# A smaller weight table in three groups of three blocks, and half a chunk of tile 0 between the groups' aggregation

## The chip, the cores and the metric

The kernel runs on one core of a Trainium2 chip. Times are device microseconds (us) of that core. The engines are called PE (TensorE: its matmuls; PEld are its weight loads), DVE (VectorE), ACT (ScalarE), POOL (GpSimd) and SP (SyncE, which here only starts DMA transfers). Lower is better.

## The reference

`x` holds 128 samples of 32 channels with 512 features. A small network turns an embedding of each sample into attention over K = 8 experts, mixes eight 32x32 weight matrices (and biases) by it, and applies the mix to the sample's channels. The result goes through a 512x512 layer with a LoRA mixture of 8 experts of rank 16, weighted by a sparsemax router, and is added to `x`:

```python
h = gelu(embedding @ W0 + b0);  h = gelu(h @ W1 + b1)
att = softmax(h @ W2 + b2)
agg_w = einsum('bk,koi->boi', att, weight[..., 0])     # the aggregation
agg_b = att @ bias_k
y = einsum('boi,bih->boh', agg_w, x) + agg_b[:, :, None]
base = y @ W_base.T + b_base
w = sparsemax(y @ W_router.T + b_router)
expert = einsum('bser,bse,ero->bso', einsum('bsd,edr->bser', y, lora_A), w, lora_B)
return x + base + expert
```

## The kernel before, in words

The 4096 rows (sample and channel) are 32 tiles of 128 rows, four samples each. All engines run programs written out by hand and joined by semaphores; nothing is planned at run time, so the order of each engine's work is the order of its code.

**Steady part.** For each tile PE first multiplies `x` by the block diagonal mixing matrix `mixm` of the tile (`mix(t)`, L620, four chunks of 128 features, eight instructions) and later multiplies the result by the projection (`project(t, ...)`, L635, 48 instructions) and by LoRA's second factor (`lora_half`, L646). The products are made precise by splitting each operand into a high and a low part, which ACT and DVE do. POOL adds the residual.

**Preamble.** This is the part that the change touches. PE computes the small network (L586, L589, L592). DVE forms the logits (L434, L436), signs and splits the weight table (L439 `wk_signed`, L441 `wk_terms`), then the attention in high and low parts (L444, L449, L451). PE transposes the attention (L598), DVE copies it out of PSUM (L454, `attT`). Then PE aggregates: nine matmuls at L602, each with a weight block of 32 rows by 128 columns of `wk_terms` as the stationary operand and 32 rows of `attT` as the moving one. Block n of the table yields 128 of the 1024 matrix entries of all 128 samples; the ninth block is the bias.

The table has 96 rows: three groups of 32, at rows 0, 32 and 64. Each holds the same kind of four terms times eight experts, for different blocks. In the kernel before, group 0 has blocks 0 to 3, group 1 has 4 to 7, and group 2 has the bias block and three blocks of zeros that nothing reads. The results go to `ps_agg`, whose blocks 0 to 3 are one PSUM bank and 4 to 7 another, and to `ps_abias` in a third bank.

**What waits for it.** After the last of the nine (`agg_mm`), ACT (L356) and DVE (L464) each copy eight pieces from `ps_agg` into `mixm` for the first eight tiles. PE's `mix(1)` waits for both (`mixm_act`, `mixm_dve`). After the copies, ACT copies `v0` (L380), splits `proj_hi` of chunk 3 (L325) and makes `y_hi` (L321); DVE copies the bias (L474).

**What fills PE meanwhile.** Tile 0 goes another way round: its `x` is multiplied by the projection first (`first_tile(c, h)`, L579, for chunk c and half h of the columns; each is one matmul that runs as two instructions), and mixed afterwards (L660). There are eight such half chunks. Before the change the order on PE is: (0,0), logits, (0,1), (1,0), (1,1), transpose, (2,0), nine aggregation matmuls, (2,1), (3,0), (3,1), two column sums (L616, which wait for POOL's `proj_sum`, L289, which waits for DVE's `proj_sum_b`, L457), `mix(1)`. On SP's queue the order is conditioning, projection chunk 0, the weight table, chunk 1, constants, chunks 2 and 3, and then tiles.

Of the kernel before, what the change touches and what calls it, by code (L numbers as in the profile page):

```python
# [13 lines left out]
P = 128  # L14
CH = 32
# [4 lines left out]
def adaln_ffn_program(nc: bass.Bass, x, cond, wk, proj, b_row, lora_b, consts, out):  # L20
# [8 lines left out]
    K = CH // TERMS  # L29
# [7 lines left out]
    NG = CH // OG  # L37
# [15 lines left out]
    with ctx:  # L53
# [3 lines left out]
        def sem(name):  # L57
            return ctx.enter_context(nc.semaphore(name))
# [45 lines left out]
        at = 0  # L104
# [7 lines left out]
        at = 0  # L112
# [10 lines left out]
        def ps_out(t):  # L123
            b = 2 * (t % BUFS)
            return ps_o_all[:, b:b + 2, :]
# [3 lines left out]
        def ps_half(t, h):  # L129
            return ps_out(t)[:, h, SMALL * (1 - h):SMALL * (1 - h) + HALF]  # L130
# [38 lines left out]
        ps_attT, ps_abias = ps_y_all[0:ROWS, 1, 128:128 + B], ps_y_all[:, 0, 256:256 + B]  # L169
# [4 lines left out]
        ps_agg = ps_o_all[:, 4:6, :].rearrange("p c (g b) -> p (c g) b", b=B)  # L174
# [6 lines left out]
        h0_mm, h0_done, h1_mm, h1_done, lg_mm = (sem(n) for n in ("h0_mm", "h0_done", "h1_mm", "h1_done", "lg_mm"))  # L181
        soft, exp_done, att_done = sem("soft"), sem("exp_done"), sem("att_done")
        att_mm, attT_done, abias_mm, abias_done = (sem(n) for n in ("att_mm", "attT_done", "abias_mm", "abias_done"))
        agg_mm, mixm_zeroed, mixm_act, mixm_dve = (sem(n) for n in ("agg_mm", "mixm_zeroed", "mixm_act", "mixm_dve"))
        agg_act, agg_dve = sem("agg_act"), sem("agg_dve")
        proj_hi_done = [sem(f"proj_hi_done{c}") for c in range(C)]
        csum_mm, wk_split = sem("csum_mm"), sem("wk_split")
# [379 lines left out]
        def _(pe):  # L567
# [7 lines left out]
            def first_tile(c, h):  # L575

                if h == 0:
                    pe.wait_ge(proj_in[c], 16)
                mm = nc.tensor.matmul(ps_out(0)[:, h, 0:HALF], proj_raw[:, c, 2 * HALF:], proj_raw[:, c, h * HALF:(h + 1) * HALF],  # L579
                                      start=(c == 0), stop=(c == C - 1), skip_group_check=True)  # L580
                if c == C - 1:
                    mm.then_inc(v0_mm, 1)
# [14 lines left out]
            pe.wait_ge(const_in, 16)  # L597
            nc.tensor.transpose(ps_attT, att[:, :, :, :].bitcast(F32).rearrange("p g n k -> p (g n k)"), ident).then_inc(att_mm, 1)  # L598
            first_tile(2, 0)
            def aggregate(n, ps):  # L600
                q, at = slice(n // 4 * CH, n // 4 * CH + CH), n % 4 * P
                return nc.tensor.matmul(ps, wk_terms[q, at:at + P], attT[q, :], start=True, stop=True)  # L602

            pe.wait_ge(attT_done, 1)
            pe.wait_ge(wk_split, 2)
            aggregate(NG, ps_abias).then_inc(abias_mm, 1)
            for n in range(NG):
                mm = aggregate(n, ps_agg[:, n, :])
            mm.then_inc(agg_mm, 1)
            first_tile(2, 1)  # L610
            for h in range(2):
                first_tile(3, h)
            pe.wait_ge(ones_set, 1)
            for h in range(2):
                pe.wait_ge(proj_sum_done, h + 1)
                mm = nc.tensor.matmul(ps_csum[:, h, :], ones[:, :], proj_sum[:, h, :], start=True, stop=True)  # L616
# [42 lines left out]
            for h in range(2):  # L659
                mm = nc.tensor.matmul(ps_half(0, h), mixm[:, 0, :], v0[:, h, :], start=True, stop=True,  # L660
                                      skip_group_check=True)
# [3 lines left out]
            for t in range(1, LAST - 1):  # L665
# [9 lines left out]
                at = FIRST_TRANSPOSE_AT if t == 1 else TRANSPOSE_AT  # L675
# [101 lines left out]
```

## Time and profile before

| | |
|---|---|
| median of 3 runs | 180.72 us (180.27 to 180.83) |
| profiled execution | 180.53 us, span 178.6 us |
| PE busy | 174.6 us, 98% of the span |
| DVE, ACT, POOL busy | 109.9, 84.1, 96.9 us |
| PE's share of the chain that ended last | 96% |

A row of a timeline gives the start in us, the duration in us, engine, line, operation, output and inputs, shapes, and how many instructions were merged into it; in brackets stands how long the engine was idle before and what ended it. PE's matmuls overlap in their pipeline: their ends are modelled, so the distance between starts is what one costs.

### The profile page before, as it was taken

How to read it: one execution, taken by the hardware profiler on the slowest of the kernel's cores; microseconds unless marked ns; L12 is line 12 of the kernel's file. 1: busy time of each engine (PE TensorE's matmuls, PEld its weight loads, DVE VectorE, ACT ScalarE, POOL GpSimd, SP SyncE). 2: the span in 40 equal slices, each digit the busy share in tenths (PEclk: the TensorE clock that was granted, in tenths of full speed). 3: DMA queues.
4: the chain of work that ended last, by engine and by line, in shares of the span. 5: the costliest groups of instructions: out<-in, count | busy, mean ns of one | idle time of the engine just before them, and what ended most of it. 6: DMA issues, size and time to landing. Idle time of an engine off the chain costs nothing.

```text
span 178.6 us, 3421 instructions
## 1 busy us (share of the span) xinstructions
PE 174.6 (98%) x1244; PEld 169.8 (95%) x1244; DVE 109.9 (62%) x387; ACT 84.1 (47%) x181; POOL 96.9 (54%) x85
## 2 busy tenths in 40 slices
PE   8999999999999999999999999999999999999993
PEld 5569999999999999999999999999999999999992
DVE  0785997675666555566655555665555566655583
ACT  4778366666454335534533454454345535433410
POOL 8279995435555444455544445555444455546460
PEclk9999999999999999999999999999999999999999
DMA  5992023344334224443433344343234534220205
GB/s 188 343 354 106 4 82 113 86 138 132 117 133 124 85 83 127 132 126 125 124 89 100 101 136 132 117 132 111 94 80 135 133 118 134 73 77 10 108 4 176
DMA packets 18704, 21.36 MB, mean 120 GB/s; under 512 B 8992, under 2 KB 9888, under 8 KB 18688
## 3 DMA queue, kind: packets, MB, share of 16 engines
q1 hardware_dynamic: 10624, 19.16, 32.7%
q10 hardware_dynamic: 8064, 1.99, 5.3%
q8 instruction: 10, 0.16, 0.5%
q14 instruction: 6, 0.05, 0.1%
HBM read 10.98 MB, written 8.39 MB: 108 GB/s over the span
## 4 chain that ended last, share of the span: by engine, by line
PE 96%; DVE 2%; DVEq 0%; issue 0%
PE ps_o L635 60%; PE ps_y L620 15%; PE ps_o L646 12%; PE ps_o L702 2%; PE ps_o L579 2%; PE ps_o L573 2%; PE ps_o L660 1%; PE ps_o L616 1%; PE ps_o L708 0%; DVE wk_terms L441 0%; PE ps_y L589 0%; DVE xs L560 0%; PE ps_o L641 0%; PE ps_y L586 0%; DVE wk_signed L439 0%; PE ps_o L602 0%
## 5 line engine op out<-in xcount | busy, mean ns | idle before, releaser
L271 POOL TENSOR_TENSOR xs<-xs,ab_row 128x512 f32<-128x512 f32 x32 | 41.5, 1296 | 66.1 <-ACT ab_row L330 66.0
L635 PE MATMUL ps_o<-proj_hi,y_hi 128*128 128x324 f32 x240 | 57.7, 322 | 0.0
L635 PE MATMUL ps_o<-proj_hi,y_lo 128*128 128x324 f32 x240 | 55.3, 311 | 0.0
L635 PE MATMUL ps_o<-proj_lo,y_hi 128*128 128x324 f32 x240 | 55.1, 311 | 0.0
L520 DVE TENSOR_TENSOR xs<-ps_o,xs 128x512 f32<-128x512 f32 x30 | 20.7, 691 | 46.1 <-PE ps_o L646 46.0
L274 POOL TENSOR_TENSOR xs<-xs,b_base 128x512 f32<-128x512 f32 x32 | 41.7, 1304 | 4.6
L635 PEld LDWEIGHTS ps_o<-proj_hi,y_lo 128*128 128x128 f32 x240 | 40.5, 188 | 0.0
L635 PEld LDWEIGHTS ps_o<-proj_lo,y_hi 128*128 128x128 f32 x240 | 40.3, 188 | 0.0
L330 ACT ACTIVATE ab_row<-csum,abias 128x512 f32<-128x512 f32 x32 | 23.2, 726 | 34.4 <-issue 34.3
L635 PEld LDWEIGHTS ps_o<-proj_hi,y_hi 128*128 128x128 f32 x240 | 38.4, 189 | 0.0
L321 ACT CAST y_hi<-ps_y 128x512 fp32r<-128x512 f32 x31 | 18.2, 587 | 42.1 <-PE ps_y L620 42.1
L620 PE MATMUL ps_y<-mixm,xs 128*128 128x128 f32 x248 | 32.6, 274 | 0.0
L620 PEld LDWEIGHTS ps_y<-mixm,xs 128*128 128x128 f32 x248 | 31.3, 191 | 0.3 <-issue 0.2
L480 DVE TENSOR_TENSOR y_lo<-ps_y,y_hi 128x512 fp32r<-128x512 f32 x31 | 21.4, 691 | 0.8 <-ACT y_hi L321 0.8
L646 PE MATMUL ps_o<-lb_hi,gT_lo 128*128 128x256 f32 x62 | 17.4, 280 | 0.0
L646 PE MATMUL ps_o<-lb_hi,gT_hi 128*128 128x256 f32 x62 | 17.3, 279 | 0.0
L646 PE MATMUL ps_o<-lb_lo,gT_hi 128*128 128x256 f32 x62 | 17.3, 279 | 0.0
L348 ACT COPY gT<-gT_parts 128x256 uint16<-128x256 uint16 x27 | 13.2, 490 | 0.0
L646 PEld LDWEIGHTS ps_o<-lb_hi,gT_hi 128*128 128x128 f32 x62 | 11.6, 188 | 0.0
L646 PEld LDWEIGHTS ps_o<-lb_hi,gT_lo 128*128 128x128 f32 x62 | 11.6, 188 | 0.0
L646 PEld LDWEIGHTS ps_o<-lb_lo,gT_hi 128*128 128x128 f32 x62 | 11.6, 188 | 0.0
L341 ACT COPY g_parts<-g 128x256 uint16<-128x256 uint16 x27 | 10.8, 401 | 1.1 <-DVE g L513 1.1
(99 smaller groups left out, 159.3 us busy)
## 6 DMA issues: line engine op xcount, KB each, us to landing
xs<-x_in_dram SPq DMA_DIRECT2D x32, 256.0 KB, 3.0
out_dram<-xs SPq DMA_DIRECT2D x30, 256.0 KB, 2.0
proj_raw<-proj_dram SPq DMA_DIRECT2D x4, 388.0 KB, 5.1
gT_parts<-g_parts ACTq DMA_TRANSPOSE x27, 2.3
lb_raw<-lora_b_dram SPq DMA_DIRECT2D x1, 256.0 KB, 6.5
b_base<-b_row_dram SPq DMA_DIRECT2D x1, 256.0 KB, 7.0
cond_sb<-cond_dram SPq DMA_DIRECT2D x1, 206.0 KB, 2.4
wk_raw<-wk_dram SPq DMA_DIRECT2D x1, 192.0 KB, 4.4
```

Of the source, the lines that this page charges most:

```text
L271: nc.gpsimd.tensor_tensor(xs[:, t, :], xs[:, t, :], ab_row[:, t % 2, :], ALU.add).then_inc(x_ab_done, 1)
L274: nc.gpsimd.tensor_tensor(xs[:, t, :], xs[:, t, :], b_base[:, :], ALU.add).then_inc(x_sum_done, 1)
L321: nc.scalar.copy(y_hi[:, t % 2, :, :], ps_y(t % 2)).then_inc(y_hi_done, 1)
L330: nc.scalar.activation(ab_row[:, t % 2, :].rearrange("p (h n) -> p h n", h=2), csum_base, ACT.Copy, scale=abias[:, t, :]).then_inc(ab_row_ ...
L341: nc.scalar.copy(g_parts[:, p, :, :], g[:, p, :].bitcast(U16).rearrange("p (n h) -> p h n", h=2)).then_inc(parted, 1)
L348: nc.scalar.copy(gT[:, p, :].bitcast(U16).rearrange("p (n h) -> p h n", h=2), gT_parts[:, p, :, :]).then_inc(joined, 1)
L480: nc.vector.tensor_tensor(y_lo[:, t % 2, :, :], ps_y(t % 2), y_hi[:, t % 2, :, :].bitcast(F32), ALU.subtract).then_inc(y_lo_done, 1)
L520: nc.vector.tensor_tensor(xs[:, t, :].rearrange("p (h n) -> p h n", h=2), ps_base(t), xs[:, t, :].rearrange("p (h n) -> p h n", h=2), ALU. ...
L573: nc.tensor.matmul(ps_warm, one.broadcast_to([P, P]), one.broadcast_to([P, 2 * P]), start=True, stop=True)
L620: return nc.tensor.matmul(ps[:, c, :], xs[:, t, c * P:(c + 1) * P], mixm[:, t, :], start=True, stop=True)
L635: mm = nc.tensor.matmul(ps_half(t, h), a[:, t % 2, c, :], b[:, c, h, :], start=(m < 2), stop=(m >= 6 * C - 2), skip_group_check=True)
L646: mm = nc.tensor.matmul(ps_base(t)[:, h], a[:, t % 2, :], b[:, h * BH:(h + 1) * BH], start=False, stop=(n == 2), skip_group_check=True)
```

## The change

The table loses its padding and has three blocks in each group: 384 columns instead of 512. By places 0 to 8 it holds blocks 0, 1, 2 (group 0), 4, 5, 6 (group 1), and the bias, 3, 7 (group 2). The three matmuls of group 2 come first. Blocks 3 and 7 write into the two banks that groups 0 and 1 write as well, so `first_tile(2, 1)` and a wait for a new semaphore stand between the three and the other six.

```diff
-            def aggregate(n, ps):
-                q, at = slice(n // 4 * CH, n // 4 * CH + CH), n % 4 * P
+            def aggregate(place, ps):
+                q, at = slice(place // 3 * CH, place // 3 * CH + CH), place % 3 * P
                 return nc.tensor.matmul(ps, wk_terms[q, at:at + P], attT[q, :], start=True, stop=True)
 
             pe.wait_ge(attT_done, 1)
             pe.wait_ge(wk_split, 2)
-            aggregate(NG, ps_abias).then_inc(abias_mm, 1)
-            for n in range(NG):
-                mm = aggregate(n, ps_agg[:, n, :])
+            aggregate(7, ps_agg[:, 3, :])
+            aggregate(8, ps_agg[:, 7, :]).then_inc(agg_third_mm, 1)
+            aggregate(6, ps_abias).then_inc(abias_mm, 1)
+            first_tile(2, 1)
+            pe.wait_ge(agg_third_mm, 1)
+            for place, n in enumerate((0, 1, 2, 4, 5, 6)):
+                mm = aggregate(place, ps_agg[:, n, :])
             mm.then_inc(agg_mm, 1)
-            first_tile(2, 1)
             for h in range(2):
                 first_tile(3, h)
...
-    wk = np.concatenate([wk, np.zeros((K, 3 * 128), wk.dtype)], axis=1)
+    wk = wk.reshape(K, 9, 128)[:, [0, 1, 2, 4, 5, 6, 8, 3, 7]]
     wk = np.repeat(wk.reshape(K, 3, -1).transpose(1, 0, 2)[:, None], 32 // K, axis=1).reshape(96, -1)
```

## Rows read from the trace of the kernel before

**Rows 1.** The page: engine PE, granted clock and transfer rate by slices.
```profile
PE 174.6 (98%) x1244; PEld 169.8 (95%) x1244; DVE 109.9 (62%) x387; ACT 84.1 (47%) x181; POOL 96.9 (54%) x85
PEclk9999999999999999999999999999999999999999
GB/s 188 343 354 106 4 82 113 86 138 132 117 133 124 85 83 127 132 126 125 124 89 100 101 136 132 117 132 111 94 80 135 133 118 134 73 77 10 108 4 176
```

**Rows 2.** The chain that ended last, in order of time: start, us, what.
```profile
6.76 0.40 DVE wk_signed L439
...
13.06 0.89 PE ps_y L620 x8
```

**Rows 3.** Timeline of DVE, 6 to 13 us.
```profile
6.68 0.47 DVE L439 TENSOR_SCALAR wk_signed<-wk_raw,cond_sb 96x512 fp32r<-96x512 f32 x1
7.19 0.75 DVE L441 SCALAR_TENSOR_TENSOR wk_terms<-wk_raw,cond_sb,wk_signed 96x512 fp32r<-96x512 f32 x1
7.86 0.15 DVE L444 RECIPROCAL rsum<-esum 128x1 f32<-128x1 f32 x1
8.05 0.27 DVE L449 TENSOR_SCALAR att<-ps_y,rsum 128x48 fp32r<-128x48 f32 x1
8.35 0.27 DVE L451 SCALAR_TENSOR_TENSOR att<-ps_y,rsum,att 128x48 fp32r<-128x48 f32 x1
9.02 0.29 DVE L454 CAST attT<-ps_y 96x128 fp32r<-96x128 f32 x1 [0.41 <-PE ps_y L598]
9.52 0.83 DVE L457 TENSOR_TENSOR proj_sum_b<-proj_raw 128x648 f32<-128x648 f32 x1 [0.21 <-DMA proj_raw<-proj_dram]
10.39 2.26 DVE L464 COPY mixm<-ps_o 32x64 f32<-32x64 f32 x8
```

**Rows 4.** Timeline of ACT, 7 to 15 us.
```profile
7.26 0.19 ACT L370 ACTIVATION_READ_ACCUMULATOR ps_y<-lg,nmx 128x1 f32 x1
8.46 0.73 ACT L325 CAST proj_hi<-proj_raw 128x648 fp32r<-128x648 f32 x1 [0.39 <-DMA proj_raw<-proj_dram]
10.19 2.17 ACT L356 COPY mixm<-ps_o 32x64 f32<-32x64 f32 x8 [1.00 <-PE ps_o L602]
12.39 0.76 ACT L380 COPY v<-ps_o 128x324 f32<-128x324 f32 x2
13.03 0.75 ACT L325 CAST proj_hi<-proj_raw 128x648 fp32r<-128x648 f32 x1
13.98 0.58 ACT L321 CAST y_hi<-ps_y 128x512 fp32r<-128x512 f32 x1 [0.21 <-PE ps_y L620]
```

**Rows 5.** Timelines of PE in narrow windows between 9 and 13 us.
```profile
8.82 0.71 PE L579 MATMUL ps_o<-proj_raw 128*128 128x324 f32 x2
9.46 0.32 PE L602 MATMUL ps_y<-attT,wk_terms 32*128 32x128 f32 x1
9.74 0.39 PE L602 MATMUL ps_o<-attT,wk_terms 32*128 32x128 f32 x4
9.85 0.28 PE L602 MATMUL ps_o<-attT,wk_terms 32*128 32x128 f32 x2
10.06 0.54 PE L579 MATMUL ps_o<-proj_raw 128*128 128x324 f32 x1
10.44 0.44 PE L579 MATMUL ps_o<-proj_raw 128*128 128x324 f32 x1
...
12.89 0.27 PE L620 MATMUL ps_y<-mixm,xs 128*128 128x128 f32 x1
```

**Rows 6.** Timeline of PEld around `mix(1)`.
```profile
12.24 0.30 PEld L616 LDWEIGHTS ps_o<-proj_sum,ones 128*128 128x128 f32 x2 [0.25 <-POOL proj_sum L289]
12.72 0.19 PEld L620 LDWEIGHTS ps_y<-mixm,xs 128*128 128x128 f32 x1 [0.18 <-issue]
```

**Rows 7.** Timeline of POOL, the addition that the column sums wait for.
```profile
10.50 1.69 POOL L289 TENSOR_TENSOR proj_sum<-proj_sum,proj_sum_b 128x324 f32<-128x324 f32 x2 [0.93 <-DVE proj_sum_b L457]
```

**Rows 8.** The page: DMA issue of the weight table, KB, us to landing.
```profile
wk_raw<-wk_dram SPq DMA_DIRECT2D x1, 192.0 KB, 4.4
```

More of the change, by code:

```diff
@@ L183, in adaln_ffn_program @@
         att_mm, attT_done, abias_mm, abias_done = (sem(n) for n in ("att_mm", "attT_done", "abias_mm", "abias_done"))
-        agg_mm, mixm_zeroed, mixm_act, mixm_dve = (sem(n) for n in ("agg_mm", "mixm_zeroed", "mixm_act", "mixm_dve"))
+        agg_mm, agg_third_mm, mixm_zeroed, mixm_act, mixm_dve = (sem(n) for n in ("agg_mm", "agg_third_mm", "mixm_zeroed", "mixm_act", "mixm_dve"))
         agg_act, agg_dve = sem("agg_act"), sem("agg_dve")
```

## The prediction

> **What bounds the kernel now.** I read the busy shares first: PE is busy for 174.6 of 178.6 us, and its clock is granted in full in every slice [rows 1]. The chain that ended last then shows where PE is not alone. It leaves PE only in the preamble, at the logits, and runs over DVE through the weight table (`wk_signed`, `wk_terms`) to the attention; from `mix(1)` at 13.06 us it is PE's own work without a gap until the last microseconds [rows 2]. So the question is by how much the change moves the start of `mix(1)`. Whatever it moves there moves the end, and everything after it is unchanged work at 100% of PE.
>
> The timelines say what sets that start. The first matmul of `mix(1)` is at 12.89 us [rows 5]. Its weight load is at 12.72, and had been idle for 0.18 us [rows 6]. Three things end together there. DVE's eight copies end at 10.39 + 2.26 = 12.65 us [rows 3], 0.07 before that load. PE's own queue is full: an instruction of 324 columns has a pitch of 0.71 - 0.44 = 0.27 us [rows 5], and from 10.44 to 12.89 there are nine of them (five of tile 0 and four of the sums), 9 x 0.27 = 2.45. And the second column sum's load waited for POOL until 12.24 [rows 6], for an addition that ended at 10.50 + 1.69 = 12.19 [rows 7]. ACT's copies end at 12.36 [rows 4], 0.3 early. There is no slack to speak of on DVE or PE.
>
> **Part 1, the shorter table.** Two DVE instructions lose 128 of 512 columns. Their slopes come from the same kinds of instruction at 48 columns: for L439 (0.47 - 0.27) / 464 columns, x 128 = 0.06 us; for L441 (0.75 - 0.27) / 464 x 128 = 0.13 us [rows 3]. Together 0.19 us; a proportional saving (a quarter of 0.47 + 0.75) would be 0.31, no saving is the other end. I take 0.19, since both kinds have a fixed part in the rows. Is something else late next? The reciprocal (7.86) needs the exponential's sum, out at 7.26 + 0.19 = 7.45 [rows 4], so it can start at 7.67. The product (2,0) of tile 0 would start 0.19 earlier too, and its chunk had landed by 8.46, when ACT began on it [rows 4]; 8.82 - 0.19 = 8.63 is behind that. So `attT` is ready at 9.12 and the aggregation starts at 9.46 - 0.19 = 9.27 us.
>
> The transfer itself shrinks from 192 KB [rows 8] to 144. At the 343 to 354 GB/s of these slices [rows 1], what is queued behind it lands 0.14 us earlier. That helps `proj_sum_b`, which waited for chunk 3 until 9.52 [rows 3]: it can end at 10.21 instead of 10.35, and POOL's additions at 12.05. The column sums thus come out of the critical place, but only by 0.14 us.
>
> **Part 2, the aggregation in two batches.** This is where the change costs. How long the nine matmuls take is not their number but their depth. The bias block and the first matmuls of groups 0 and 1 all start by 9.48; each group works through its own queue, the third of a group starting at 9.74 and the fourth at 9.85, ending at 10.13 [rows 5]. So before, three groups ran side by side, four deep: 0.67 us from start to `agg_mm`. After, the three of group 2 run alone, three deep, and then groups 0 and 1 side by side, three deep. The depth is six, not four, and tile 0's half chunk stands between.
>
> Step by step, from the start of the aggregation:
> - group 2's third matmul starts 9.74 - 9.46 = 0.28 later;
> - the full array's product starts 10.06 - 9.85 = 0.21 after the last small one [rows 5];
> - its two instructions: 10.06, 10.44, and one pitch more, 10.71, so 0.65;
> - back to the small blocks: the product (2,0) started its second instruction at 8.82 + 0.27 = 9.09, its slot was over at 9.36 to 9.37, and the small ones began at 9.46: 0.09;
> - three deep again: 0.28 to the third start, and 10.13 - 9.85 = 0.28 to its end.
>
> The sum is 0.28 + 0.21 + 0.65 + 0.09 + 0.28 + 0.28 = 1.79 us, against 0.67: `agg_mm` comes 1.12 later, less the 0.19 of part 1, so 0.93 later, at 11.06 us.
>
> The wait for `agg_third_mm` itself costs nothing: the matmul that raises it ended about 0.6 us earlier, under the half chunk. Behind it on PE stand the six matmuls, which are what ACT and DVE wait for; the cover costs them its 0.65 us.
>
> At the two changes between 128-row and 32-row products, 0.09 and 0.21 us went by in the row; neither can be told from the wait for `attT` or from a load with certainty, so each new pair of changes is between 0 and 0.30. I take 0.30, from the two nearest rows. The Trainium skill speaks to this: TensorEngine Tiling (Array Packing), Key Properties, says that changing the tiling mode "drains the TensorE", while a change of tile within the mode does not. By that rule the change adds one more pair of drains, and the sum stays as it is; without it the pair would be free, and the total 0.3 less.
>
> **Who starts later.** ACT began its copies 0.06 after `agg_mm`, at 10.19 [rows 4]; now at 11.12, and ends them at 13.29. DVE did not wait for the aggregation before: it began at 10.39 because `proj_sum_b` ended at 10.35 [rows 3]. Now `proj_sum_b` ends at 10.21 and DVE waits until 11.11 and ends at 13.37, which is 0.72 later than 12.65. The load of `mix(1)` follows 0.07 behind, at 13.44, its matmul at 12.89 + 0.72 = 13.61.
>
> PE's own queue would be ready before: between 10.06 and 12.89 it has 0.65 - 0.10 = 0.55 us less to do (the half chunk is already done), and starts on it at 9.27 + 0.28 + 0.21 + 0.65 + 0.09 + 0.28 + 0.21 = 10.99. That gives 10.99 + 2.83 - 0.55 = 13.27. So even there PE is 0.38 late, and it then idles for some 0.34 us more, waiting for DVE.
>
> Is the delay eaten up behind `mix(1)`? ACT's `v0` would end at 13.15 + 0.93 = 14.08, and PE wants it at 13.61 + 0.89 = 14.50 [rows 2, 4]. ACT's cast of `proj_hi` would end at 13.78 + 0.93 = 14.71, and `y_hi` would be wanted at 13.98 + 0.72 = 14.70; the 0.21 us that ACT sat idle before `y_hi` [rows 4] are used up, and nothing is added. After that PE has no gap into which a delay could vanish.
>
> The sum for the profiled execution is 180.53 + 0.72 = 181.25 us. That execution lies 0.19 below the median of the runs, 180.72, so against the median I forecast 180.72 + 0.72 = 181.4 us, 0.4% slower.
>
> **The rivals.**
>
> A: half the price. The six matmuls slip in behind the half chunk without any gap and the first batch hands over without one (0.30 less), or the table's saving is the proportional 0.31 (0.12 less). For it: PE loads weights ahead elsewhere, and the 0.09 may be the wait for `attT`. Against: at 10.06 the full array visibly waited for the small ones. With both, 0.72 - 0.42 = 0.30: 181.0 us, which can't be told from no change.
>
> B, the other side: the aggregation is not what `mix(1)` waits for. If the six small matmuls run in their row groups while the half chunk is still in the array, the copies start on time. It decides from the point where `agg_mm` is out by 10.33, which lets DVE start at 10.39 as before: 1.06 us after the start of the aggregation instead of 1.79. Then PE starts 0.14 to 0.19 earlier, with the table and with POOL: 180.72 - 0.19 = 180.5 us. For it: groups 0, 1 and 2 do start side by side in the row. Against: these are all 32 rows deep, while the half chunk uses all 128.
>
> C: worse than the sum. Each change of shape costs a product's whole modelled tail, 0.44 - 0.27 = 0.17 us beyond its slot, in all places, and ACT's chain (copies, `v0`, `proj_hi`, `y_hi`), which has its slack used up, becomes the last: then the 0.93 of ACT and some 0.2 of tails reach PE, +1.1: 181.8 us.
>
> D: the edit does less than it says: if DVE's instructions don't get shorter, the chain starts at 9.46 again and the sum is 0.19 more, 181.6 us; it is in the forecast's own range.
>
> **How the numbers follow.** The forecast with D has 0.58, A 0.24, B 0.10, C 0.08. The forecast's own range, with D and A's saving one at a time, is 181.1 to 181.7. Medians of this kernel differ by up to 0.3% (0.54 us: 180.18 to 181.26) without meaning anything. The range for 8 in 10 reaches from 180.5 (B's value; half of B is left out) to 181.9 (C and the spread of the runs). Slower by over 0.3%: most of the forecast (0.50 of 0.58), whose value, 181.44, is only 0.18 above that bound, and all of C: 0.58. Faster by over 0.3%: the lower part of B and the scatter, 0.05. The rest, 0.37, is no difference to be seen.
>
> **What would show it.** In the profile after: the table's instructions at about 0.41 and 0.62 us; the aggregation starting at about 9.27; DVE's eight copies starting near 11.1 with an idle time of about 0.9 us released by L602; ACT's idle time before its copies up from 1.00 to about 1.9; `mix(1)` near 13.6 with PE idle before it for about 0.3, released by the DVE copies; and from there on the same chain 0.7 later. The forecast is wrong if the copies start before 10.6, or if `mix(1)` starts late and the end doesn't.

## The result, and the profile after

The kernel after takes 181.17 us (median of 11 runs, 180.9 to 181.5), the kernel before 180.72 us (11 runs, 180.27 to 180.84). The ratio is 1.0027, 95% interval 1.0019 to 1.0035: +0.45 us by the medians, where the prediction had +0.72. Two more sets taken with the experiments gave 1.0039 (1.0024 to 1.0053) and 1.0041 (1.0025 to 1.0056), which is +0.7 us; by their medians they are +0.78 and +0.44. (The ratios are taken over all runs and are not quotients of the medians.) All three say slower, by an amount around the bound of 0.3% that was set for "a difference to be seen".

The profiled execution of after took 180.9 us, its span 179.1. First the timeline of PE, from the transpose on (the counterpart of [rows 5]; L603, L621, L625 and L665 are before's L602, L616, L620 and L660):

```profile
8.29 0.31 PE L598 MATMUL ps_y<-const_sb,att 128*96 128x128 f32 x1 [0.32 <-DVE att L451]
8.44 0.71 PE L579 MATMUL ps_o<-proj_raw 128*128 128x324 f32 x2
9.08 0.43 PE L603 MATMUL ps_o<-attT,wk_terms 32*128 32x128 f32 x2
9.36 0.27 PE L603 MATMUL ps_y<-attT,wk_terms 32*128 32x128 f32 x1
9.55 0.81 PE L579 MATMUL ps_o<-proj_raw 128*128 128x324 f32 x2
10.29 0.56 PE L603 MATMUL ps_o<-attT,wk_terms 32*128 32x128 f32 x6
10.78 1.36 PE L579 MATMUL ps_o<-proj_raw 128*128 128x324 f32 x4
11.97 1.25 PE L621 MATMUL ps_o<-proj_sum,ones 128*128 128x324 f32 x4
13.28 1.13 PE L625 MATMUL ps_y<-mixm,xs 128*128 128x128 f32 x8
14.24 1.26 PE L665 MATMUL ps_o<-v,mixm 128*128 128x324 f32 x4
```

The small matmuls stand in two batches, with the half chunk at 9.55 between. The third of group 2 (the bias, at 9.36) is 0.28 us behind the first (the second matmul starts 0.16 to 0.17 after the first, the next 0.11 to 0.12 after that), the full array follows 0.19 later, and the six begin 0.74 after that.

The timeline of DVE (counterpart of [rows 3]):

```profile
6.13 0.16 DVE L434 TENSOR_TENSOR lg<-ps_y,cond_sb 128x8 f32<-128x8 f32 x1
6.40 0.41 DVE L439 TENSOR_SCALAR wk_signed<-wk_raw,cond_sb 96x384 fp32r<-96x384 f32 x1
6.84 0.61 DVE L441 SCALAR_TENSOR_TENSOR wk_terms<-wk_raw,cond_sb,wk_signed 96x384 fp32r<-96x384 f32 x1
7.46 0.16 DVE L444 RECIPROCAL rsum<-esum 128x1 f32<-128x1 f32 x1
8.64 0.29 DVE L454 CAST attT<-ps_y 96x128 fp32r<-96x128 f32 x1 [0.41 <-PE ps_y L598]
9.14 0.83 DVE L457 TENSOR_TENSOR proj_sum_b<-proj_raw 128x648 f32<-128x648 f32 x1 [0.22 <-DMA proj_raw<-proj_dram]
10.90 2.28 DVE L464 COPY mixm<-ps_o 32x64 f32<-32x64 f32 x8 [0.93 <-PE ps_o L603]
```

The two table instructions take 0.41 and 0.61 us, where 0.41 and 0.62 were predicted. The copies now wait 0.93 us for L603, where before they followed `proj_sum_b` without waiting. On ACT and on PE's weight loads (counterparts of [rows 4] and [rows 6]):

```profile
7.24 0.19 ACT L370 ACTIVATION_READ_ACCUMULATOR ps_y<-lg,nmx 128x1 f32 x1
10.90 2.19 ACT L356 COPY mixm<-ps_o 32x64 f32<-32x64 f32 x8 [2.06 <-PE ps_o L603]
13.25 0.97 PEld L625 LDWEIGHTS ps_y<-mixm,xs 128*128 128x128 f32 x8 [0.54 <-ACT mixm L356]
```

PE's loads stand idle for 0.54 us before `mix(1)`. The view names ACT's copies, which ended at 13.09; DVE's ended at 10.90 + 2.28 = 13.18, and the load came 0.07 behind those, as before.

Whether the rest of the kernel changed is seen in the busy times by stretches: columns are the stretch in us, its length, then busy time and instructions of PE, PEld, DVE, ACT and POOL, granted clock, DMA share and GB/s. The last stretch starts at tile 1's projection. After, and then before:

```profile
16.15:179.10 162.95, 160.01 (x1176) 159.71 (x1174) 100.58 (x361) 73.75 (x158) 85.27 (x68) 1.00 0.34 104
```

```profile
15.69:178.60 162.91, 160.01 (x1176) 159.71 (x1174) 101.50 (x362) 73.66 (x158) 86.30 (x69) 1.00 0.34 104
```

PE is busy for 160.01 us with 1176 matmuls in both. The two profiles differ ahead of that stretch, by 16.15 - 15.69 = 0.46 us.

### The profile page after: what moved, and what is told of

It reads as the page before. It is cut to its first block, busy times and chain, and to the rows that moved or that the text cites. A ratio compares the mean times of both kernels' runs of the same rounds, so it can differ in the third digit from the quotient of the medians.

```text
span 179.1 us, 3421 instructions
## 1 busy us (share of the span) xinstructions
PE 174.8 (98%) x1244; PEld 169.3 (95%) x1244; DVE 109.1 (61%) x387; ACT 84.2 (47%) x181; POOL 96.8 (54%) x85
## 4 chain that ended last, share of the span: by engine, by line
PE 96%; DVE 2%; issue 0%; ACT 0%; DVEq 0%; ACTq 0%
PE ps_o L640 60%; PE ps_y L625 16%; PE ps_o L651 12%; PE ps_o L707 2%; PE ps_o L579 2%; PE ps_o L573 2%; PE ps_o L665 1%; PE ps_o L621 1%; PE ps_o L603 0%; PE ps_o L713 0%; PE ps_y L586 0%; DVE wk_terms L441 0%; DVE xs L560 0%; PE ps_y L589 0%; PE ps_o L646 0%
## 5 line engine op out<-in xcount | busy, mean ns | idle before, releaser
L625 PE MATMUL ps_y<-mixm,xs 128*128 128x128 f32 x248 | 32.7, 275 | 0.1
L625 PEld LDWEIGHTS ps_y<-mixm,xs 128*128 128x128 f32 x248 | 31.2, 191 | 0.7 <-ACT mixm L356 0.5
```

The source lines that it names most:

```text
L625: return nc.tensor.matmul(ps[:, c, :], xs[:, t, c * P:(c + 1) * P], mixm[:, t, :], start=True, stop=True)
```

## The experiments

Two quantities separate the causes. **A** is the start of the aggregation (the first L602, or its like in the other kernels). **V** is the start of tile 0's mixing product (L660 or its like), which follows the first matmul of `mix(1)` by 0.89 us in before and by 0.96 in after. V - A holds what the order costs; A holds the table and whatever happens before it. The execution's time minus V is the unchanged rest. For before, next to [rows 5], the logits and V:

```profile
6.40 0.17 DVE L434 TENSOR_TENSOR lg<-ps_y,cond_sb 128x8 f32<-128x8 f32 x1
13.78 1.26 PE L660 MATMUL ps_o<-v,mixm 128*128 128x324 f32 x4
```

| kernel | A | V | V - A | time | time - V |
|---|---|---|---|---|---|
| before | 9.46 | 13.78 | 4.32 | 180.53 | 166.75 |
| after | 9.08 | 14.24 | 5.16 | 180.90 | 166.66 |
| x1, before again | 9.67 | 13.99 | 4.32 | 180.74 | 166.75 |
| x9, before a third time | 9.09 | 13.43 | 4.34 | 180.08 | 166.65 |
| x5, after again | 9.07 | 14.23 | 5.16 | 180.91 | 166.68 |
| x10, after a third time | 9.23 | 14.40 | 5.17 | 181.05 | 166.65 |
| x2, table only | 9.58 | 13.90 | 4.32 | 180.64 | 166.74 |
| x3, order only | 9.53 | 14.69 | 5.16 | 181.46 | 166.77 |
| x4, split, four deep | 9.37 | 14.30 | 4.93 | 181.12 | 166.82 |
| x6, no chunk between | 9.69 | 14.39 | 4.70 | 181.07 | 166.68 |
| x7, six first | 8.90 | 13.95 | 5.05 | 180.59 | 166.64 |
| x8, six copies | 8.92 | 13.80 | 4.88 | 180.58 | 166.78 |
| x11, POOL makes the table, no chunk | 9.16 | 14.02 | 4.86 | 180.74 | 166.72 |
| x12, POOL makes the table, else before | 9.78 | 15.27 | 5.49 | 182.02 | 166.75 |

These are single profiled executions. V - A repeats to 0.02 us for one order, A scatters by up to 0.6 for one kernel, and the rest is constant to 0.2.

A scatters for more than one reason. In most profiles it follows the logits by a fixed distance (3.06 us in all three of before), but in x3 and x4 it came 3.24 and 3.29 behind them: the first table instruction (L439) started 0.14 and 0.23 us later than the logits would have let it, and the table's transfer is listed with 5.1 and 4.9 us to landing, against 4.0 to 4.4 in the profiles of before.

**x1, x9: the kernel before, unchanged.**

> The kernel before, unchanged, for a second profile. In the first profile of before the logits were formed at 6.40 us and PE's products of 324 columns took 0.78 and 0.63 us until 5.6 us; in the profile of after they were formed at 6.13 and the same products took 0.44. If that is the change's doing, this profile shows 6.40 again. If it varies from run to run whatever the kernel, the logits may stand anywhere between 6.1 and 6.4, and mix(1) starts at 12.82 to 12.89 all the same, because DVE's copies start behind proj_sum_b, which waits for a transfer. Time 180.7 us.

> The kernel before, for a third profile. So far the logits (L434) stood at 6.40, 6.61, 6.71 and 6.82 us in the four profiles with no half chunk inside the aggregation, and at 6.04 to 6.29 in the six with one. If that goes with the order, they stand above 6.35 again here; if it is the execution's own scatter, they may stand below it. Either way the time from the start of the aggregation to L660 is 4.32 us, and the execution's time is that product's start plus 166.75 us.

The first gave 180.74 us, with the logits at 6.61 and `mix(1)` at 13.10: both lie outside the ranges expected (6.1 to 6.4, 12.82 to 12.89), and V - A was 4.32 all the same. The second gave 180.08 us, with the logits at 6.03. The DVE and PE timelines of x9:

```profile
6.03 0.16 DVE L434 TENSOR_TENSOR lg<-ps_y,cond_sb 128x8 f32<-128x8 f32 x1
10.02 2.27 DVE L464 COPY mixm<-ps_o 32x64 f32<-32x64 f32 x8
9.09 0.32 PE L602 MATMUL ps_y<-attT,wk_terms 32*128 32x128 f32 x1
13.43 1.26 PE L660 MATMUL ps_o<-v,mixm 128*128 128x324 f32 x4
```

So early logits come without the new order too (x11 below, with no half chunk in between, had them at 6.19), and with nothing changed they come with 0.45 us (against the first profile of before) to 0.66 us (against x1) less time. Whether the order makes them likelier stays open: all seven profiles with the half chunk inside the aggregation had them at 6.29 or earlier, of the seven without it only x9 and x11 did. What scatters is seen on PE: the product L589 and tile 0's first products. In x1 and in x5 they read

```profile
4.63 0.80 PE L589 MATMUL ps_y<-h,cond_sb 128*128 128x128 f32 x2
5.22 1.23 PE L579 MATMUL ps_o<-proj_raw 128*128 128x324 f32 x2
```

```profile
4.72 0.49 PE L589 MATMUL ps_y<-h,cond_sb 128*128 128x128 f32 x2
5.05 0.71 PE L579 MATMUL ps_o<-proj_raw 128*128 128x324 f32 x2
```

with the granted clock shown as 1.00 in both. Two profiles of the unchanged kernel before differ in the same way (x9 has 0.51 and 0.71 where x1 has 0.80 and 1.23). Why the same instructions take 1.6 to 1.7 times as long in one execution, no run here shows.

**x5, x10: the kernel after, unchanged.**

> The kernel after, unchanged, timed again and with a second profile. In four profiles the time from the start of the aggregation (A) to tile 0's mixing product (L660 or its like) was 4.32 us wherever the nine matmuls stood in one batch and 5.16 where they stood in the order of after, however early or late A was. Theory: it is 5.16 again, and A follows from when the logits are formed, which differs by up to 0.6 us between executions of any of the kernels. Rival (the early logits of the first profile of after belong to the new order): logits at 6.1 to 6.2 again and A at 9.1. Time 181.1 to 181.3 us, ratio 1.002 to 1.003.

> The kernel after, for a third profile and a third set of times. By the order: logits below 6.3 us; by scatter: anywhere from 6.0 to 6.8. From the start of the aggregation to L665 5.16 us, the execution's time that start plus 166.7. If executions of both kernels scatter alike, the difference of the medians is 0.84 - 0.19 = 0.65 us, ratio 1.0036; the first set had 1.0027, the second 1.0039.

Medians 181.3 us (5 runs; before 180.52 beside it) and 181.06 us (7 runs; before 180.62), the ratios given at the top. V - A was 5.16 and 5.17. The logits stood at 6.09 and 6.26, and in x5 A was 9.07: these two profiles look as the rival (early logits belong to the order) had it, and only x9 and x11 speak against it.

**x2: the table only.**

```diff
-                q, at = slice(n // 4 * CH, n // 4 * CH + CH), n % 4 * P
+                q, at = slice(n // 4 * CH, n // 4 * CH + CH), min(n % 4, 2) * P
...
-    wk = np.concatenate([wk, np.zeros((K, 3 * 128), wk.dtype)], axis=1)
+    wk = wk.reshape(K, 9, 128)[:, [0, 1, 2, 4, 5, 6, 8, 3, 7]]
```

> The table of 384 columns alone, nine matmuls in one batch, four deep, in the order before. Blocks 3 and 7 read the third block of their group a second time, so these two blocks of the mix are not the reference's. Theory (the chain through the table sets the start of the aggregation, the copies follow): aggregation 0.19 us earlier, PE's own queue 0.19 earlier, mix(1) 0.14 to 0.19 earlier, time 180.5 to 180.6 us, ratio 0.9990 to 0.9992. Rival (the reciprocal waits for the exponential as soon as the table is shorter, and the copies wait for proj_sum_b): at most 0.05 us, ratio 0.9997 to 1.0000.

180.53 us, ratio 0.9991 (0.9979 to 1.0004): as expected, but the interval holds 1, so it is the profile that decides.

```profile
6.71 0.17 DVE L434 TENSOR_TENSOR lg<-ps_y,cond_sb 128x8 f32<-128x8 f32 x1 [0.59 <-PE ps_y L592]
9.58 0.32 PE L602 MATMUL ps_y<-attT,wk_terms 32*128 32x128 f32 x1
13.90 1.26 PE L660 MATMUL ps_o<-v,mixm 128*128 128x324 f32 x4
```

The aggregation started 9.58 - 6.71 = 2.87 us after the logits, in before 9.46 - 6.40 = 3.06: the 0.19 of the prediction. V - A stayed 4.32, so PE's queue handed it on in full.

**x3: the order only, the table at 512 columns.**

```diff
-    wk = wk.reshape(K, 9, 128)[:, [0, 1, 2, 4, 5, 6, 8, 3, 7]]
+    wk = wk.reshape(K, 9, 128)[:, [0, 1, 2, 4, 5, 6, 8, 3, 7]].reshape(K, 3, 3 * 128)
+    wk = np.concatenate([wk, np.zeros((K, 3, 128), wk.dtype)], axis=2)
```

> The order of after (three of group 2, half chunk, wait, six matmuls), with the table left at 512 columns (three blocks and one of zeros in each group). Theory: everything that after costs comes from the order, and the shorter table gave back up to 0.19 us; so 0.45 + 0.1 to 0.2 over before: 181.3 to 181.4 us, ratio 1.003 to 1.0036. Rival (the table saves nothing, because the reciprocal then waits for the exponential): the same as after, 181.17 us, ratio 1.0025.

181.27 us, ratio 1.0042 (1.0024 to 1.0060), V - A 5.16 as in after. The order alone costs 0.84 us in the profile (5.16 - 4.32). The times agree (0.76, 0.43 to 1.08), but their interval also holds after's ratio, so by themselves they do not decide between the theory and the rival.

**x4: two batches with before's groups, four deep in all.**

```diff
-            for n in range(NG):
+            for n in (0, 4, 1, 5):
+                aggregate(n, ps_agg[:, n, :])
+            first_tile(2, 1)
+            for n in (2, 6, 3, 7):
                 mm = aggregate(n, ps_agg[:, n, :])
             mm.then_inc(agg_mm, 1)
-            first_tile(2, 1)
```

> The table and the groups of before, but the nine matmuls in two batches with the half chunk between: bias, 0, 4, 1, 5, then tile 0's (2,1), then 2, 6, 3, 7. The depth in all stays four and there is no new wait; only the half chunk and one pair of changes between 32-row and 128-row products are added ahead of agg_mm. Theory (each pair of changes costs 0.30 us, and DVE's copies then hold mix(1)): agg_mm 0.17 + 0.21 + 0.65 + 0.09 + 0.17 + 0.28 = 1.57 us behind the start instead of 0.67, copies of DVE from 11.08, mix(1) at about 13.5, +0.6 us, 181.3 us, ratio 1.0034. Rival (changes are free, it is the depth of six that costs): agg_mm 1.27 behind the start, copies from 10.8, mix(1) at 13.2, +0.3 us, 181.0 us, ratio 1.0017.

181.12 us, ratio 1.0025 (1.0011 to 1.0038). The timeline of PE, and DVE's copies:

```profile
9.37 0.43 PE L602 MATMUL ps_o<-attT,wk_terms 32*128 32x128 f32 x4
9.74 0.81 PE L579 MATMUL ps_o<-proj_raw 128*128 128x324 f32 x2
10.48 0.44 PE L602 MATMUL ps_o<-attT,wk_terms 32*128 32x128 f32 x4
10.96 2.27 DVE L464 COPY mixm<-ps_o 32x64 f32<-32x64 f32 x8 [0.41 <-PE ps_o L602]
```

The copies start 1.59 us behind A. With the pair of changes it was to be 1.57 and the engine's reaction of 0.05, without it 1.27 and the same reaction; so the pair cost about 0.27 us here. The time by itself would fit both. V - A is 0.61 more than before. The changes between 32-row and 128-row products are therefore paid for, and this order, with no deeper batches and no new wait, already has most of the cost.

**x6: the half chunk back behind the aggregation, the wait bare.**

```diff
-            first_tile(2, 1)
             pe.wait_ge(agg_third_mm, 1)
             for place, n in enumerate((0, 1, 2, 4, 5, 6)):
                 mm = aggregate(place, ps_agg[:, n, :])
             mm.then_inc(agg_mm, 1)
+            first_tile(2, 1)
```

> The kernel after with the half chunk back behind the aggregation: three matmuls, the wait for agg_third_mm bare, six matmuls. Theory (the copies then start at A + 1.24, and PE's own queue sets mix(1), with 0.52 us more ahead of it than in the kernel before): A to L665 is 4.32 + 0.52 = 4.84 us instead of 5.16, 0.3 us less than after: 180.85 us, ratio 1.0007. Rival (the half chunk covers a long wait, and without it PE stands for as much as it saves): 5.1 us or more, 181.1 to 181.3 us, ratio 1.002 to 1.003.

180.61 us against 180.52, ratio 1.0014 (0.9992 to 1.0035; one of the twelve runs took 182.5 us and widens it). V - A fell to 4.70, further than the 4.84 expected. PE's timeline:

```profile
9.69 0.43 PE L603 MATMUL ps_o<-attT,wk_terms 32*128 32x128 f32 x2
9.96 0.27 PE L603 MATMUL ps_y<-attT,wk_terms 32*128 32x128 f32 x1
10.18 0.56 PE L603 MATMUL ps_o<-attT,wk_terms 32*128 32x128 f32 x6
```

The wait is for the second of the three matmuls, not the third (the bias, whose bank nobody else writes). The six begin 0.49 us behind A, 0.22 behind the third's start. The 1.24 us to the copies that was expected, less 0.56 for three deep and 0.06 for the reaction, had them begin near 0.62, at the third's end; the copies began at 10.79 - 9.69 = 1.10. What is left of the delay is the second batch behind the first: the first 128-row product starts 0.98 us behind A (10.67) where before it was 0.60, the 0.38 that V - A is above before's 4.32. So the half chunk's 0.65 us and two changes cover a wait of 0.2 us at most.

**x7: the six side by side with the bias first, then the half chunk, then blocks 3 and 7.**

```diff
-            aggregate(7, ps_agg[:, 3, :])
-            aggregate(8, ps_agg[:, 7, :]).then_inc(agg_third_mm, 1)
             aggregate(6, ps_abias).then_inc(abias_mm, 1)
+            for place, n in ((0, 0), (3, 4), (1, 1), (4, 5), (2, 2), (5, 6)):
+                mm = aggregate(place, ps_agg[:, n, :])
+                if place in (2, 5):
+                    mm.then_inc(agg_third_mm, 1)
             first_tile(2, 1)
-            pe.wait_ge(agg_third_mm, 1)
-            for place, n in enumerate((0, 1, 2, 4, 5, 6)):
-                mm = aggregate(place, ps_agg[:, n, :])
-            mm.then_inc(agg_mm, 1)
+            pe.wait_ge(agg_third_mm, 2)
+            aggregate(7, ps_agg[:, 3, :])
+            aggregate(8, ps_agg[:, 7, :]).then_inc(agg_mm, 1)
```

> The kernel after with the batches turned round: the bias and the six of groups 0 and 1 side by side first (three deep), the half chunk, then blocks 3 and 7 of group 2 (two deep). Theory (depth times pitch): agg_mm comes 0.11 us earlier, A to L665 is 5.05 us, 181.05 us, ratio 1.0018. Rival (the number of batches and the half chunk cost, not the depth): 5.16 us as in after, ratio 1.0025.

180.77 us, ratio 1.0020 (1.0009 to 1.0032), V - A 5.05 as expected: one matmul less of depth is 0.11 us. It is the depth of a group that counts, not the number of matmuls: the half chunk follows the first batch of seven 0.48 us behind A (9.38 - 8.90), after's first batch of three 0.47.

**x8: six copies instead of eight on ACT and on DVE.**

```diff
-            lay_out_mix(slice(0, EARLY), quadrants).then_inc(mixm_act, 1)
+            lay_out_mix(slice(0, EARLY), quadrants[:6]).then_inc(mixm_act, 1)
...
-            lay_out_mix(slice(0, EARLY), quadrants).then_inc(mixm_dve, 1)
+            lay_out_mix(slice(0, EARLY), quadrants[:6]).then_inc(mixm_dve, 1)
```

> The kernel after, with six instead of eight copies each on ACT and DVE ahead of mix(1); two pieces of each engine's share of the first tiles' mix are left out (they stay zero). Theory (mix(1) waits for DVE's copies, and PE's own queue is the next limit, 0.26 to 0.3 us ahead): the copies end 0.55 earlier, but A to L665 falls only from 5.16 to about 4.87 us, PE has no idle time before mix(1); 180.9 us, ratio 1.001. Rival (the copies alone set it): 5.16 - 0.55 = 4.61 us, 180.6 us, ratio 0.9994. Rival (the order costs PE's own time only): 5.16 us, 181.17.

180.86 us, ratio 1.0011 (1.0001 to 1.0022), V - A 4.88, against 4.87 expected. Counted from A, ACT's copies end 0.55 us and DVE's 0.59 us earlier than in after, and only 0.28 of it arrives. In PEld's timeline the idle time before `mix(1)` is gone:

```profile
11.55 1.01 PEld L621 LDWEIGHTS ps_o<-proj_sum,ones 128*128 128x128 f32 x4
12.64 1.13 PEld L625 LDWEIGHTS ps_y<-mixm,xs 128*128 128x128 f32 x8
```

This splits the 0.84 us of the order: 4.88 - 4.32 = 0.56 is PE's own queue, 5.16 - 4.88 = 0.28 is the wait for the copies.

**x11, x12: POOL makes `wk_terms`.** The experiments suggested that the reciprocal, which stands behind the table on DVE, could be freed. The edit, on x6's kernel and on before:

```diff
-            dve.wait_ge(wk_split, 1)
-            nc.vector.scalar_tensor_tensor(wk_terms[:, :], wk_raw[:, :], is_lo[0:ROWS], wk_signed[:, :].bitcast(F32),
-                                           ALU.mult, ALU.add).then_inc(wk_split, 1)
...
-            pool.wait_ge(wk_split, 2)
+            pool.wait_ge(wk_in, 16)
+            pool.wait_ge(cond_in, 16)
+            nc.gpsimd.tensor_scalar(wk_lo[:, :], wk_raw[:, :], is_lo[0:ROWS], None, ALU.mult).then_inc(wk_lo_done, 1)
+            pool.wait_ge(wk_split, 1)
+            pool.wait_ge(wk_lo_done, 1)
+            nc.gpsimd.tensor_tensor(wk_terms[:, :], wk_lo[:, :], wk_signed[:, :].bitcast(F32), ALU.add).then_inc(wk_split, 1)
```

> The kernel of x6 (short table, two batches, no half chunk between) with wk_terms made by POOL in two steps (the product with is_lo while DVE waits for the logits, then the sum) instead of by DVE. Theory (after the exponential DVE then has nothing in front of the reciprocal, which follows 0.03 us behind the exponential's sum; in the profile of x6 it was 0.36 later): the aggregation starts 0.3 us earlier where the logits are late, and not at all where they are early, since the reciprocal already follows the exponential there. PE's queue sets mix(1), so it goes through: 0.1 to 0.3 us less than x6, ratio to the kernel before 0.9985 to 1.0005. Rival (POOL is too slow with the table, or disturbs DVE): PE waits for wk_terms after attT, ratio 1.002 or more.

> The kernel before with wk_terms made by POOL in the same two steps; table of 512 columns, one batch. Theory: the aggregation starts up to 0.39 us earlier (7.86 to 7.47 for the reciprocal), and PE's queue with it, but DVE's copies stay behind proj_sum_b, which waits for a transfer until about 9.5, so mix(1) gains 0.07 to 0.2 us: ratio 0.9989 to 0.9996. Rival (the copies are not the limit): the whole 0.3 to 0.4, ratio 0.998. Rival (POOL too slow): PE waits for the table, ratio above 1.001.

Both missed, and in both it was the rival that came: POOL disturbs DVE (x11), POOL is late with the table (x12). x11: 180.95 us, ratio 1.0023 (1.0013 to 1.0034); x12: 181.73 us, ratio 1.0074 (1.0055 to 1.0092). In x11's profile the logits were early (6.19), the reciprocal waited 0.67 us for the exponential, and the aggregation began 2.97 us behind the logits, no sooner than in after: for early logits that was expected. But V - A rose from 4.70 to 4.86, and the median was no better than x6's either: DVE's `proj_sum_b` took longer beside POOL, and the column sum waited 0.40 us for what follows from it.

```profile
9.20 1.39 DVE L460 TENSOR_TENSOR proj_sum_b<-proj_raw 128x648 f32<-128x648 f32 x1 [0.19 <-DMA proj_raw<-proj_dram]
12.48 0.30 PEld L624 LDWEIGHTS ps_o<-proj_sum,ones 128*128 128x128 f32 x2 [0.40 <-POOL proj_sum L295]
```

In x12 the aggregation itself waited for POOL (0.23 us), and the column sums for 0.71. The timelines of DVE and POOL in x12:

```profile
6.70 0.91 DVE L445 TENSOR_SCALAR wk_signed<-wk_raw,cond_sb 96x512 fp32r<-96x512 f32 x1
9.76 2.08 DVE L460 TENSOR_TENSOR proj_sum_b<-proj_raw 128x648 f32<-128x648 f32 x1 [0.55 <-DMA proj_raw<-proj_dram]
6.66 1.56 POOL L285 TENSOR_SCALAR wk_lo<-wk_raw,cond_sb 96x512 f32<-96x512 f32 x1 [2.16 <-DMA wk_raw<-wk_dram]
9.60 1.55 POOL L291 TENSOR_TENSOR proj_sum<-proj_raw 128x648 f32<-128x648 f32 x1
11.98 1.70 POOL L295 TENSOR_TENSOR proj_sum<-proj_sum,proj_sum_b 128x324 f32<-128x324 f32 x2 [0.84 <-DVE proj_sum_b L460]
```

DVE's `proj_sum_b` takes 2.08 us instead of 0.83 when POOL's addition started just before it: it ends 0.69 behind POOL's 11.15. POOL's later start pushed its own instruction onto DVE's, and the column sums wait for both. No version here that computes everything beat the kernel before; x6 comes closest, and its interval holds 1.

## Why the prediction was right, point by point

- **What bounds.** That everything behind `mix(1)` is rigid held in all profiles: time minus V lies between 166.64 and 166.82 us in the table above.
- **The table, 0.19 us.** x2 measured 0.19 between logits and aggregation. In the three profiles of after it was less, 2.95 to 2.98 against 3.06. The reciprocal there started at 7.46, right behind the exponential's sum at 7.24 + 0.19 = 7.43. The prediction put the next limit at 7.45 and the reciprocal at 7.67, a margin of 0.22, and took both as fixed to each other. They are not. ACT's chain hangs on `h`, not on the logits: from the start of L366 (`h`) over a table load of 1.28 us to the exponential's sum it took 2.16 to 2.18 us in all profiles. In after, x5 and x10 the logits came 0.84 to 0.87 us behind L366, where the profile of before had 1.11; then ACT's chain holds the reciprocal, and half of the table's saving is lost. That the logits are early is not enough: x7 and x8 had them at 6.05 and 6.04, but 1.18 and 0.99 behind L366, and kept the whole saving (2.85 and 2.88 us to A). After, and then x7:

```profile
5.26 0.37 ACT L366 ACTIVATE h<-ps_y,cond_sb 128x128 f32<-128x128 f32 x1 [0.58 <-PE ps_y L589]
```

```profile
4.87 0.37 ACT L366 ACTIVATE h<-ps_y,cond_sb 128x128 f32<-128x128 f32 x1 [0.58 <-PE ps_y L589]
6.05 0.16 DVE L434 TENSOR_TENSOR lg<-ps_y,cond_sb 128x8 f32<-128x8 f32 x1
7.30 0.15 DVE L444 RECIPROCAL rsum<-esum 128x1 f32<-128x1 f32 x1
```

- **The transfer, 0.14 us.** Not shown. `proj_sum_b` started at 9.52, 9.44 and 9.16 in the three profiles of before and at 9.14, 9.07 and 8.99 in those of after; the scatter is larger than the term. It had no weight: in after the column sums' loads did not wait for POOL.
- **The aggregation, 1.79 us against 0.67.** Its terms measured 0.28, 0.19 (0.21 in the sum), 0.74 (half chunk and change back, 0.65 + 0.09 in the sum). From A to the copies it is 10.90 - 9.08 = 1.82 us, before it was 0.73: 1.09 more, where the sum had 1.12. ACT's idle time before its copies was 2.06 us, where about 1.9 was to be seen. x4 confirms the price of the changes and x7 that of the depth.
- **The drain.** The rule of the Trainium skill (TensorEngine Tiling (Array Packing), Key Properties) agrees with x4: 1.59 us from A to the copies, where 1.62 was expected with the changes priced at 0.30 us the pair and 1.32 without a price. No run separates the drain itself from the load that follows it.
- **DVE's copies late by 0.72.** By the sum against before, the order's part was 0.91 (0.72 + 0.19); measured 0.84. The missing 0.07 is one step: I moved `mix(1)`'s matmul by as much as its load, 12.72 to 12.89. Before, the array was still busy at 12.72 and set the 0.17. After, it is idle when the load comes, and the matmul follows 0.03 behind (13.25, 13.28). From load to V it is 14.24 - 13.25 = 0.99 us in after, 13.78 - 12.72 = 1.06 in before.
- **PE's own queue.** Forecast 0.38 late plus 0.34 idle, with the table's 0.19 already taken off; so 0.57 for the order. x8 measured 0.56, and 0.28 for the copies.
- **The sum.** 0.84 - 0.19 = 0.65 us (0.75 with the smaller saving of the early executions), against 0.72 forecast. The sets of times gave about 0.5, 0.7 and 0.7 by their ratios, 0.45, 0.78 and 0.44 by their medians. Against the first set the forecast was 0.27 high. By V - A and the constant rest, before's median of 180.72 means an A of 9.65, after's 181.17 an A of 9.35 (181.17 - 166.66 - 5.16): 0.30 apart, where the table explains 0.19 at most. The remainder, 0.11 us or more, is close to what the constant rest itself scatters (0.10 among the three profiles of before), and the start differs from run to run by more. The medians of the other reordered kernels are less above before's than their V - A says as well (x3 0.54 us against 0.84, x4 0.40 against 0.61). Whether the new order brings early starts more often, which would do that, stays open.
- **Small slips.** 9 x 0.27 is 2.43 us, not 2.45 (the 2.45 is the distance of the two starts, 10.44 and 12.89). The 0.10 taken off the half chunk is not explained; it is about 0.38 - 0.27, the longer first step at 10.06. Neither moves the forecast by more than 0.02.
- **The rivals.** By the first set's time alone A's 181.0 us was nearer to the measured 181.17 than the forecast's 181.4; it is the profiles that decide. A (no price for the changes, or a table that saves 0.31) falls with x4 and with x2's 0.19. B (the copies start on time, 180.5 us) falls with the 0.93 us that DVE waits. C (ACT becomes last) did not come: ACT's idle time before `y_hi` was used up as forecast, and nothing was added. D: the table did get shorter.
- **The call.** "Slower by over 0.3%" had 0.58, "no difference" 0.37; the ratio 1.0027 falls just into the second, 1.0039 and 1.0041 into the first. The prediction let medians of one kernel differ by 0.3%; those of before were 180.72, 180.72, 180.52 and 180.62 us in the four sets taken, 0.11% apart.

## What to carry to other kernels

Count small matmuls on separate row groups by the depth of the deepest group: a group that is made to run alone, here because it writes the PSUM banks of the others, costs its whole depth, and work placed between batches adds itself and two changes of shape to whatever waits for the last batch. (Three balanced groups side by side, with no order between them, would be three deep; no run here tried that, so none shows that the separation was needed.) A filler is only worth its place if the wait under it is longer than the filler; here 0.65 us covered 0.2. When a change moves one stage of a preamble, measure that stage from event to event (V - A here, good to 0.02 us) rather than by the kernel's time, whose start scattered by 0.6.

## What the runs showed of the hardware that was not expected

- Matmuls of a 32-row group have a pitch of 0.11 us (0.17 from the first to the second), and three groups run side by side at that pitch: x7's seven in its first batch took no longer than after's three.
- The same early PE instructions took 0.80 us in one execution and 0.49 in another of kernels with an identical start, at a granted clock shown as 1.00; it goes with up to 0.66 us of the kernel's time (x1 against x9; 0.58 of it is there at A).
- DVE's addition of two SBUF operands (128x648) took 0.83 us alone, 1.03 beside POOL's addition for its first 0.3 us (x1), 1.39 in x11 and 2.08 in x12. In each it ended 0.69 us behind POOL's. The Trainium skill (SBUF — State Buffer, Who interferes with whom) says that a DVE instruction with two SBUF inputs contends with a GpSimd instruction that reads SBUF; these runs agree, and the constant distance to POOL's end looks like a DVE that is held rather than slowed. One row does not fit and stays open: in x12 DVE's `wk_signed` (96x512, a single table as input) took 0.91 us instead of 0.47 beside POOL's `wk_lo`, and ended 0.61 us before it, while in x11 it took its usual 0.41 (384 columns) wholly inside POOL's 1.56.
